# A four-layer graph network: node work in four pieces of columns, and two projections moved

### What does this kernel compute?

```python
h = relu(layernorm(x))                       # ahead of each layer
# layer 0: cosine-weighted sum of neighbours
Wh = h @ W + b;  sim = cos(Wh[src], Wh[dst])
x += scale * (c0*sum(base*relu(sim)*Wh[dst]) + c1*sum(-base*relu(-sim)*Wh[dst]) + c2*Wh)
# layer 1: mean of edge_attr_64 at dst, then a perceptron of three matrices
x += relu(relu(concat(mean(edge_attr_64, dst), h) @ W0 + b0) @ W1 + b1) @ W2 + b2
# layer 2: xi = h[src], xj = h[dst]; _bn normalises over all edges
x += segment_max(relu(_bn(relu(_bn(concat(xi, xj - xi) @ W1 + b1)) @ W2 + b2)), src)
# layer 3
m = silu(silu(concat(h[src], h[dst], edge_attr_16, d) @ ew1 + eb1) @ ew2 + eb2)
x += h + silu(concat(h, segment_sum(m, src)) @ nw1 + nb1) @ nw2 + nb2
```

### Which lines change?

All node work between a fetch and a spread is put in one block, in pieces of 12, 12, 12 and 16 columns, with a semaphore a piece: VectorE takes a piece as soon as its fetches land, and GpSimd spreads a piece as soon as it is normalised or projected. `normalise`, `project`, `project_and_place`, `fetch_ends`, `fetch_and_sum`, `perceptron`, `layer1` and `store_x` go. Layer 0's normalisation and projection move from the start into `place_and_unpack`, where GpSimd now spreads all marks first and then the rows. Layer 2's projection moves from the nodes to the edges: the scan and the gathers carry `h`, and the loop of `layer2_first` multiplies by `w_x` and `w_n`.

```diff
+def chunk_norm(c, st, st_sem, rooted, count, x, h, t, m, r, w):
+    v = c.nc.vector
+    st.run(v.tensor_reduce(m, x, AX_X, ALU.add))
+    st.run(v.tensor_scalar(m, m, 1.0 / D, None, ALU.mult))
+    st.run(v.tensor_tensor(h, x, spread(m, D), ALU.subtract))
+    st.run(v.tensor_tensor(t, h, h, ALU.mult))
+    st.run(v.tensor_reduce(r, t, AX_X, ALU.add))
+    v.tensor_scalar(r, r, 1.0 / D, LN_EPS, ALU.mult, ALU.add).then_inc(st_sem, 1)
+    st.eng.wait_ge(rooted, count)
+    st.run(v.reciprocal(r, m))
+    return v.scalar_tensor_tensor(h, h, 0.0, spread(r, D), ALU.max, ALU.mult)
...
+def place_and_unpack(c, n, coupling, w, b, coeff, scale):     # GpSimd's part
+            pool.wait_ge(S["zero_made"], 1)
+            for j in range(NJ):
+                nc.gpsimd.indirect_dma_start(c.same, bass.IndirectOffsetOnAxis(c.first[:, j:j + 1], 0),
+                                             zero[:, :], None).then_inc(c.spot_sem, 16)
+            for k in range(NB):
+                pool.wait_ge(S["kept"], k + 1)
+                for j in range(4 * k, 4 * k + 4):
+                    nc.gpsimd.indirect_dma_start(c.src_rows, bass.IndirectOffsetOnAxis(c.first_pair[:, j:j + 1], 0),
+                                                 wh[:, j, :], None).then_inc(c.spot_sem, 16)
...
+def layers_0_to_2(c, n, w0, b0, w1, b1, w2, b2):              # GpSimd's and VectorE's parts
+    CH = [(0, 12), (12, 24), (24, 36), (36, NJ)]
+            for k, (lo, hi) in enumerate(CH):
+                for j in range(lo, hi):
+                    nc.gpsimd.indirect_dma_start(agg[:, j, :], None, c.seg_rows,
+                                                 bass.IndirectOffsetOnAxis(c.last_pair[:, j:j + 1], 0))\
+                        .then_inc(fetched[k], 16)
+            for k, (lo, hi) in enumerate(CH):
+                pool.wait_ge(S["normed"], k + 1)
+                for j in range(lo, hi):
+                    nc.gpsimd.indirect_dma_start(c.src_rows, bass.IndirectOffsetOnAxis(c.first_pair[:, j:j + 1], 0),
+                                                 h[:, j, :], None).then_inc(c.spot_sem, 16)
...
+            def before(k):   # wait fetched[k]; residual, chunk_norm, sum of 8 tables, mean, each on the piece
+            def behind(k):   # per batch: wait out, add b2, add to xs; then chunk_norm of the piece
+            before(0)
+            before(1)
+            behind(0)
+            before(2)
+            behind(1)
+            before(3)
+            behind(2)
+            behind(3)
...
 def layer2_first(...):                                        # PE's and VectorE's parts
+            def combine(g):
+                pe.wait_ge(S["filled"], g.n + 1)
+                if g.late(2):
+                    pe.wait_ge(S["added"], g.n - 1)
+                t.matmul(up[g.s2][:, :], w_x, a[g.s2][:, :], start=True, stop=False)
+                pe.wait_ge(S["kept"], g.n + 1)
+                t.matmul(up[g.s2][:, :], w_n, qs[g.s2][:, :], start=False, stop=True).then_inc(S["u_up"], 1)
+            def body(g):
+                turn(g)
+                combine(g)
-            quads(pe, turn, 0, HU)
+            quads(pe, body, 0, HU)
...
+            def keep(g):                                      # ScalarE
+                act.wait_ge(S["t_up"], g.n + 1)
+                nc.scalar.copy(qs[g.s2][:, :], qt[g.s2][:, :]).then_inc(S["kept"], 1)
...
-                dve.wait_ge(S["filled"], g.n + 1)
+                dve.wait_ge(S["u_up"], g.n + 1)
-                v.tensor_tensor(u[g.s][:, :], a[g.s2][:, :], qt[g.s][:, :], ALU.add).then_inc(S["added"], 1)
+                v.tensor_scalar(u[g.s][:, :], up[g.s2][:, :], b1, None, ALU.add).then_inc(S["added"], 1)
...
+def layers_2_to_3(c, k, h, w_src, b_src, loads):              # fetch, layer 2's end, norm, projection, spread
+            for b in range(NB):
+                pool.wait_ge(S["kept"], b + 1)
+                for j in range(4 * b, 4 * b + 4):
+                    nc.gpsimd.indirect_dma_start(c.src_wide, bass.IndirectOffsetOnAxis(c.first[:, j:j + 1], 0),
+                                                 wide[:, j, :], None).then_inc(c.spot_sem, 16)
...
+def last_nodes(c, h, agg, w_x, w_a, b_hid, w_out, b_out, out):  # fetch, layer 3's perceptron, store by pieces
+            v.tensor_tensor(c.xs[:, :, :], c.xs[:, :, :], h[:, :, :], ALU.add).then_inc(S["begun"], 1)
...
-                        layer0_nodes(c, nodes, ins[7], ins[8], ins[10], ins[11])
                         lay_edges(c, KF, KB)
```

More of the change, by code:

```diff
@@ L936, in project @@
[L936 to L982, removed]
@@ L1018, in _ @@
         @block.tensor
         def _(pe):
[L1020 to L1025, removed]
-            turn(0)
[L1028 to L1043, removed]
+            def turn(k):
+                if k in first_batch:
+                    pe.wait_ge(S["normed"], first_batch[k] + 1)
+                if k >= 2:
+                    pe.wait_ge(S["taken"], k - 1)
+                for j in range(4):
+                    mm = nc.tensor.transpose(up[k % 2][0:D, j * P:(j + 1) * P], h[:, 4 * k + j, :], c.ident[:, :])
+                mm.then_inc(S["turned"], 1)
@@ new lines, in _ @@
+            pe.wait_ge(S["weights"], 64)
+            turn(0)
+            for k in range(NB):
+                if k + 1 < NB:
+                    turn(k + 1)
+                pe.wait_ge(S["taken"], k + 1)
+                if k >= 2:
+                    pe.wait_ge(S["kept"], k - 1)
+                for j in range(4):
+                    mm = nc.tensor.matmul(res[k % 2][:, j * D:(j + 1) * D], ht[k % 2][:, j * P:(j + 1) * P], ws[:, :],
+                                          start=True, stop=True)
+                mm.then_inc(S["made"], 1)
@@ L1045, in _ @@
+            pe.wait_ge(S["kept"], NB)
+            for j in range(NJ):
+                mm = nc.tensor.matmul(acc[0:1, 0:D], c.middle[:, j:j + 1], wh[:, j, :], start=(j == 0),
+                                      stop=(j == NJ - 1))
+            mm.then_inc(S["mids"], 1)
         @block.scalar
         def _(act):
[L1047 to L1065, removed]
@@ L1087, in fetch_ends @@
-def fetch_ends(c, seg, width, agg, carry):
-    nc = c.nc
-    base = c.carried
-    at = c.last_pair if seg is c.seg_rows else c.last
-    c.fetched += 16 * NJ
-    c.carried += 16 if carry is not None else 0
-    with nc.Block() as block:
-        @block.gpsimd
-        def _(pool):
-            for j in range(NJ):
-                nc.gpsimd.indirect_dma_start(agg[:, j, :], None, seg,
-                                             bass.IndirectOffsetOnAxis(at[:, j:j + 1], 0)).then_inc(c.fetch_sem, 16)
-            pool.wait_ge(c.fetch_sem, c.fetched)
-        @block.sync
-        def _(sp):
-            if carry is not None:
-                sp.dma_start(carry, seg[EP - 2, :].partition_broadcast(P)).then_inc(c.carry_sem, 16)
-                sp.wait_ge(c.carry_sem, base + 16)
@@ new lines, in _ @@
+            a = nc.scalar
+            for k, (lo, hi) in enumerate(CH):
+                act.wait_ge(S["var_made"], k + 1)
+                a.activation(m[:, 0:hi - lo], r[:, 0:hi - lo], ACT.Sqrt).then_inc(S["rooted"], 1)
+            for k in range(NB):
+                act.wait_ge(S["turned"], k + 1)
+                if k >= 2:
+                    act.wait_ge(S["made"], k - 1)
+                a.copy(ht[k % 2][:, :], up[k % 2][0:D, :]).then_inc(S["taken"], 1)
+            act.wait_ge(S["zero_made"], 3)
@@ new lines, in _ @@
+            for k in range(4):
+                dve.wait_ge(S[f"unpack_in{k % 2}"], 16 * (k // 2 + 1))
+                rows = buf[k % 2][:, :, :].rearrange("p u (k f) -> p u k f", k=T)
+                at = slice(k * CU * T, (k + 1) * CU * T)
+                v.tensor_copy(c.dsti[:, at].rearrange("p (u k) -> p u k", k=T), rows[:, :, :, 18])
+                v.tensor_copy(coupling[:, at].rearrange("p (u k) -> p u k", k=T), rows[:, :, :, 17])\
+                    .then_inc(S["unpacked"], 1)
+            dve.wait_ge(S["acts"], 1)
@@ new lines, in _ @@
+            st.run(v.tensor_reduce(small[:, 1:2], mixes[:, 0:3], AX_X, ALU.add))
+            st.run(v.reciprocal(small[:, 2:3], small[:, 1:2]))
+            st.run(v.tensor_scalar(mixes[:, 0:3], mixes[:, 0:3], small[:, 2:3], None, ALU.mult))
+            v.tensor_tensor(mixes[:, 3:4], mixes[:, 0:1], mixes[:, 1:2], ALU.subtract)
+            dve.wait_ge(S["acts"], 4)
+            v.scalar_tensor_tensor(sc[:, :], sc[:, :], 0.0, small[:, 3:4], ALU.max, ALU.add)
+            dve.wait_ge(S["mids"], 1)
@@ L1627, in layer0_nodes, with two, ps @@
-        keep_rows(c, wh)
-def layer0(c, n):
+            return local.enter_context(nc.sbuf_tensor("st_" + name, shape, dt))
+        def two(name, shape):
+            return [sb(f"{name}{s}", shape) for s in range(2)]
+        def ps(name):
+            return [local.enter_context(nc.psum_tensor(f"st_p{name}{s}", [P, 512], F32)) for s in range(2)]
```

(236 more changed lines are left out.)

732 lines of the change are left out of this document (308 added, 424 removed).

### What does the profiler show before the change?

The page is one execution under the profiler, slowest core; times in us unless marked ns, Lnnn a source line. Parts: engine busy times, 40 slices in busy tenths (PEclk is TensorE's granted clock), DMA queues, the critical chain, the costliest instruction groups (busy, mean ns, idle before and its releaser), DMA issues. The chain is left out here.

```text
span 12963.9 us, 172373 instructions
## 1 busy us (share of the span) xinstructions
PE 7238.4 (56%) x36262; PEld 6077.9 (47%) x36262; DVE 6147.7 (47%) x18450; ACT 2508.4 (19%) x6796; POOL 9357.9 (72%) x8449
## 2 busy tenths in 40 slices
PE   4444444666666666388888842121123737777775
PEld 3444444555555555288888832111112424444443
DVE  4444444555555555255555542222225835555553
ACT  1000000111111111022222210000002514444442
POOL 4888887777777777777777746777774057777775
PEclk9999999555555555556665565555556958888887
DMA  5666664222222222333333322333335826666663
GB/s 148 111 112 111 113 112 75 21 21 21 21 21 21 21 22 21 84 100 101 101 102 101 100 80 78 92 91 93 91 92 160 296 66 153 153 149 154 152 153 90
DMA packets 1680990, 1233.63 MB, mean 95 GB/s; under 512 B 1064231, under 2 KB 1258680, under 8 KB 1678394
## 3 DMA queue, kind: packets, MB, share of 16 engines
q1 hardware_dynamic: 1082762, 706.72, 19.9%
q0 software_dynamic: 450496, 243.21, 15.9%
q10 hardware_dynamic: 147680, 283.11, 5.9%
HBM read 708.94 MB, written 523.19 MB: 95 GB/s over the span
## 5 line engine op out<-in xcount | busy, mean ns | idle before, releaser
L2266 POOL DMA_INDIRECT l_q<-node_rows,l_idx x1616 | 1700.5, 1052 | 499.5 <-issue 460.8
L583 POOL DMA_INDIRECT agg_part<-ag_sums,ag_row x1076 | 1723.3, 1602 | 460.5 <-issue 320.0
L1353 POOL DMA_INDIRECT l_q<-node_rows,l_idx x1616 | 1609.1, 996 | 503.6 <-issue 483.6
L875 POOL DMA_INDIRECT records<-pl_rec,pl_place x1612 | 1583.6, 982 | 505.8 <-issue 410.1
L1845 POOL DMA_INDIRECT l_q<-node_rows,l_idx x1616 | 1528.8, 946 | 499.4 <-issue 492.4
L1866 PE MATMUL l_qt<-ident,l_q 128*128 128x128 f32 x808 | 225.1, 434 | 1627.2 <-DMA l_q<-node_rows,l_idx 1627.2
L752 PE MATMUL pl_picks<-pl_table,pl_pick 104*128 104x64 f32 x3224 | 1028.2, 438 | 0.0
L887 POOL DMA_INDIRECT agg_part<-pl_sums,pl_row x536 | 841.2, 1569 | 163.4 <-issue 123.5
L2430 DVE TENSOR_TENSOR_SCAN l_seg<-l_marks,l_seg,l_msg 128x512 f32<-128x512 bf16 x404 | 519.1, 1285 | 902.3 <-ACT l_msg L2368 684.6
L1912 DVE TENSOR_TENSOR_SCAN l_a<-l_marks,l_a,l_vt 128x512 f32<-128x512 bf16 x202 | 258.5, 1280 | 1451.5 <-PE l_qt L1866 1451.5
L1866 PEld LDWEIGHTS l_qt<-ident,l_q 128*128 128x128 f32 x808 | 144.4, 217 | 1708.0 <-DMA l_q<-node_rows,l_idx 1708.0
(11 more groups left out here) (343 smaller groups left out, 18717.1 us busy)
## 6 DMA issues: line engine op xcount, KB each, us to landing
src_wide<-zeros SPq DMA_DIRECT2D x404, 256.0 KB
l_vr<-src_rows SPq DMA_DIRECT2D x404, 256.0 KB, 2.7
l_vr<-src_wide SPq DMA_DIRECT2D x404, 256.0 KB
seg_wide<-l_ob ACTq DMA_DIRECT2D x404, 256.0 KB
l_q<-node_rows,l_idx POOLq DMA_INDIRECT x4848, 2.5
src_rows<-zeros SPq DMA_DIRECT2D x404, 128.0 KB
l_marks<-same_as_before SPq DMA_DIRECT2D x404, 128.0 KB, 3.1
seg_rows<-l_ob ACTq DMA_DIRECT2D x202, 256.0 KB, 2.1
```

The source lines that it names most:

```text
L583: nc.gpsimd.indirect_dma_start(c.agg_parts[n], bass.IndirectOffsetOnAxis(row[g.s][:, k:k + 1], 0), sums[g.s][:, k, :], None, compute_op=AL ...
L875: nc.gpsimd.indirect_dma_start(c.records, bass.IndirectOffsetOnAxis(place[r.s][:, k:k + 1], 0), rec[r.s][:, k, :], None).then_inc(S[f"rec_ ...
L1353: nc.gpsimd.indirect_dma_start(q[g.s][:, k, h * D:(h + 1) * D], None, c.node_rows, bass.IndirectOffsetOnAxis(idx[g.s // 2][:, h, g.s2 * T ...
L2266: nc.gpsimd.indirect_dma_start(q[g.s][:, k, 0:D], None, c.node_rows, bass.IndirectOffsetOnAxis(idx[g.s // 2][:, g.s2 * T + k:g.s2 * T + k ...
```

### What were the times without the change?

| what | before |
|---|---|
| time, median of 3 | 12937.42 us |
| the profiled execution's own time | 12965.62 us |
| its span | 12963.9 us |
| POOL busy | 9357.9 us (72%) |
| PE busy | 7238.4 us (56%) |
| DVE busy | 6147.7 us (47%) |
| ACT busy | 2508.4 us (19%) |
| mean granted TensorE clock | 0.68 of full speed |

### What happened to the run time?

The edit saved 1.8% of the run time.

The changed kernel takes 12722.63 us (median of 4 runs, 12717.55 to 12738.34) against 12940.14 us for the kernel before (median of 4 by now): the ratio is 0.982, with a 95% interval of 0.9802 to 0.9839. The profiled execution took 12738.34 us, its span is 12736.6 us.

A forecast was written before the change was run, and what follows sets the result against it. It took GpSimd's chain of indirect transfers, with node work in series, as the bound where the change acts; 78 + 89 + 45 + 35 - 20 - 3 = 224 us off 12937 gave 12,713 us, range 12,640 to 12,800 (8 in 10).

The forecast's parts named there:

- What bounds the gaps: Between the edge loops: a chain of indirect transfers on GpSimd with node work in series between them.
- the terms that the forecast named: Whole kernel, in us: start 78, first gap 89, second gap 45, end 35, less 20 and 3; sum 224 saved.
- The first gap: Layer 0's fetch to layer 2's first gather: 221 us for 310, 89 saved, as node work runs beside transfers.
- The second gap: Between layers 2 and 3: 179 us for 224, 45 saved.
- the step that failed: Second gap: overlap is not free; some 57 us of VectorE work slows 130 us of transfers, giving 179 us.
- layer 0's normalisation: After its move from the start, it collides with the marks' spread: 20 us lost.
- The end: From layer 3's fetch to the end, 153.5 us before: only four of 13 batches remain behind the fetch, 35 us saved.
- The start: Loses layer 0's node work, between 25.5 and 107.0 us; zeroing, ending near 57 us, is waited for: 78 us saved.
- Layer 2's longer chain per unit: Layer 2's edge loop: 3 us charged; if pace-setting, 1.5 us on 202 units costs 303, about 13,016 us; slower 0.02.

### Why was the prediction right?

The forecast was 12,713 us, a gain of 224; the measured time is 12722.63 us, a gain of 217.5 by the medians and a ratio of 0.982 (0.9802 to 0.9839), and the traces' spans differ by 227.3. What bounds the gaps was seen rightly; that the total came so close is in part luck. By the traces the terms that the forecast named came to 266 us in place of 224, with errors of up to 26 us in both directions, and the stages that it took for unchanged gave 39 back, 25 of them in the placing of the edges. The main cause of the gain is that the node work between two edge loops now runs beside GpSimd's fetches and spreads. With the same pieces and blocks, but with VectorE waiting for all fetches and GpSimd for the last piece, the kernel took 12968.37 us, ratio 0.9997 (0.9986 to 1.0009) to the kernel before: nothing of the gain was left, and the two gaps and the end were together 215 us longer than in the changed kernel. Point by point:

- What bounds the gaps. The forecast said a chain of transfers on GpSimd with node work in series. That held: without overlap the gap between layers 0 and 2 is 65 us of fetches, 164 of node work, 64 of spreads and 33 of starts and loads, 326 in all; with it the gap is 232.5.
- The first gap was forecast at 221 us and is 232.5: 78 us saved for 89. Some 9 of the missing 11 go with TensorE's clock: in the run with layer 0's node work put back at the start, whose gap has the same code, the granted clock around the last piece was 0.69 to 0.71 of full speed in place of 0.50 (1.2 GHz), and the gap took 223.0 us. The forecast did not consider the clock.
- The second gap was forecast at 179 us and is 153.2: 70 us saved for 45. This is the step that failed, the price of VectorE's work beside GpSimd's calls. The forecast let 57 us of VectorE's work and what else stands in the gap add 49 us to 130 us of transfers, and took as its example the fetch of before, where the 52 calls took 85 us beside operations of 3.68 us. Measured, the gap is 23 us over 130: the fetches took 74.1 us, 10 over the undisturbed 64, beside 44 us of VectorE's work, the spreads behind them 65.6, and 12 us stand behind the last spread. The pieces cut VectorE's operations to about 1 us, and a call waits for the one operation that it meets: 26 us of additions of 3.68 us each lengthened the calls of the fetch before by 19 us, 36 us of operations with two inputs, but of at most 1.02 us each, those of this fetch by 10.
- The same step failed on layer 0's normalisation, which moved beside GpSimd's spread of the marks: 20 us were charged, but the marks took 67 us, and the stretch with the rows behind them 145.8 for 143.2, so 2.6 us.
- The end was forecast to save 35 us and saved 46: 38 us of work, the last piece's four batches and the store among it, are left behind the last fetch.
- The start was forecast to save 78 us and saved 72.6: the laying out of the edges began 75 us earlier, because a small load that it waits for was begun 81 us earlier but took 8.2 us to be there, beside the zeroing's transfers, in place of 2.6; and from there to the first aggregation it was 28.5 us in place of 26.0.
- The forecast took the stages between for unchanged. The placing stage was not: 3112.8 us for 3087.8, and 3130 to 3132 in four of five experiments with layer 0's work moved. The whole difference lies in one line's calls of GpSimd, of which one takes up to 1.38 us in most turns in place of 0.95, beside an operation of VectorE. With that work put back at the start the stage took 3084.7, and the kernel 12765.45 us, ratio 0.9836 (0.981 to 0.9862). So the move's 73 us left 48 in the profiled run and 28 to 31 in the three of those four that start as early. Idle fills of VectorE ahead of the laying out, which shift the start, brought 3084.8 us at one length and 3130.7 at another. Which delay gives which pace could not be foretold, and the 29 instructions by which those two differ leave the code's place as another reading.
- Layer 2's longer chain per unit, the way in which it could have ended slower and for which 3 us were charged, cost nothing: both loops together took 2494.3 us for 2496.5. PE was busy 852 us of 1700 in place of 334, and GpSimd issued 1362 gathers in place of 1359.
- Moving layer 2's product to the edges was right in kind, though the forecast gave it no term of its own. With the product back on the nodes the gap was 264.7 us, no longer than with the product on the edges and the spreads held back (267.2): but for 5 us of its first batch it was hidden behind the spreads already, and moving it only lets pieces be spread early, worth 32 us.

### What carries over to other kernels?

Where one engine's queue of small transfers stands on both sides of a block of arithmetic, cut the arithmetic into pieces with a semaphore each, and judge it by running the same pieces without the overlap: here the two gaps were 29 us longer in pieces without overlap than before, and the overlap won 215 over the gaps and the end. Price a collision of two engines by the length of the single operation that a call can meet, not by the busy share, and keep VectorE's operations short beside GpSimd's transfers. When work ahead of a long loop in which two engines collide once a turn is moved, compare that loop's time per turn in both traces, even where its code is the same.

### What did the runs show of the hardware?

A call of GpSimd for an indirect transfer waits for the VectorE operation with two SBUF inputs that is running when it begins, as a rule, and not for a reduction: in the first gap of the changed kernel 24 of 25 calls that began within such an addition, subtraction or product were lengthened, and none of 4 within a reduction. From the first fetches of the changed kernel:

```profile
7547.70 0.96 DVE L1626 TENSOR_TENSOR st_agg<-st_agg,st_t 128x768 f32<-128x768 f32 x1
7547.79 1.68 POOL L1508 DMA_INDIRECT st_agg<-seg_rows,last_pair  x1 [0.30 <-issue]
7550.80 0.95 DVE L1427 TENSOR_REDUCE st_m<-xs 128x12 f32<-128x768 f32 x1
7551.03 0.94 POOL L1508 DMA_INDIRECT st_agg<-seg_rows,last_pair  x1 [0.30 <-issue]
```

Behind the addition, which ends at 7548.66, the call ends 0.81 us later, after 1.68 us; beside the reduction it takes its usual 0.94. In the kernel before, two calls meet one addition of 3.74 us: the one that began 0.03 us behind its start took 0.94, and the next, begun inside it, took 3.28 and ended 0.81 us behind it:

```profile
7606.26 3.74 DVE L1159 TENSOR_TENSOR l_total<-l_total,l_part 128x3380 f32<-128x3380 f32 x1 [3.60 <-DMA l_part<-agg_part]
7606.29 0.94 POOL L1127 DMA_INDIRECT l0e_agg<-seg_rows,last_pair  x1 [0.30 <-issue]
7607.53 3.28 POOL L1127 DMA_INDIRECT l0e_agg<-seg_rows,last_pair  x1 [0.30 <-issue]
```

Some operations with one input hold a call too. A copy in the same fetch, which ends at 7578.78, made one take 2.54 us and end 0.82 us behind it:

```profile
7576.86 1.92 DVE L1157 COPY l_total<-l_part 128x3380 f32<-128x3380 f32 x1 [2.73 <-DMA l_part<-agg_part]
7577.06 2.54 POOL L1127 DMA_INDIRECT l0e_agg<-seg_rows,last_pair  x1 [0.30 <-issue]
```

The Trainium skill says on its page "SBUF — State Buffer", in the section "SBUF: two separate sides", that VectorE and GpSimd share a pair of ports under an exclusive lock, which whichever starts first keeps for its whole instruction, and that an operation with two SBUF inputs takes it against a GpSimd operation that reads SBUF. The trace agrees on what VectorE's operation does to a call (1.68 us beside the addition, 0.94 beside the reduction). It does not agree the other way round: in the placing stage, where the call began 0.01 us first and took 0.95, VectorE's operation still took 0.62 us, 0.03 over its usual 0.59, and was not held to the call's end.

Not expected was what this does in a loop: 0.1 us in the order of two starts makes a call 1.32 or 0.95 us long, the loop can keep the longer form through nearly all of its 134 turns (124 to 128 such calls in four traces, 94 in the changed kernel's, none in the other three), and a stage of unchanged code takes 3085 to 3132 us. TensorE's clock had no part in it: in the middle of that stage the granted clock was 0.50 in one of the 3085 us traces and 1.00 in another, and likewise among those of 3130 to 3132 us.
